# Token attention and packed linear layer of a deep transformer kernel put into one loop over batches

## The diff under test

The two last blocks become one loop of 12 iterations over batches, in which attention of batch i, its products of batch i - 1 and the linear layer of batch i - 3 stand side by side. Channels of one head are brought into adjacent rows (by permuted copies of Wq, Wk, and by loading Wm, bq and the head mask in 16 pieces each), so that the score products contract over 32 rows (four row tiles, 16 products a batch) and the value products write 32 rows each. The softmax's four VectorE operations and its exponential take a whole batch (128 x 2048) at once; the division comes after the value product, with the inverse sums spread and transposed. Normalising of rows goes from VectorE to GpSimd. Some loads of other layers share a semaphore with their neighbours now.

```diff
-            k.load(sp, "f0_w", wt[:, :, :], w["W"])
+            k.load(sp, "f0_out", wt[:, :, :], w["W"])
...
-            k.load(sp, "f1_gw", gw_whole[:, :, :], dram["f1_gw"])
+            k.load(sp, "f1_small", gw_whole[:, :, :], dram["f1_gw"])
...
 def load_token_attention(k, sp, dram, a):
-    for name in ("proj", "ones", "w", "brow", "bcol", "of_head", "of_pair"):
-        dst = a[name]
-        k.load(sp, "a3_consts", dst[tuple(slice(None) for _ in dst.shape)], dram["a3_" + name])
+
+    H, HJ = 16, 4
+    HD = P // H
+    k.load(sp, "a3_consts", a["proj"][:, :, :], dram["a3_proj"])
+    k.load(sp, "a3_consts", a["ones"][:, :], dram["a3_ones"])
+    k.load(sp, "a3_consts", a["w"][:, :, :], dram["a3_w"][:, 0:3, :])
+    k.load(sp, "a3_consts", a["brow"][:, :, :], dram["a3_brow"])
+    k.load(sp, "a3_consts", a["bm"][:, :], dram["a3_bcol"])
+    k.load(sp, "a3_consts", a["value_head"][:, :], dram["a3_of_pair"][:, 0, 0:HJ])
+    wm, bcol, of_head = (dram["a3_" + name].rearrange(how, h=H) for name, how in (
+        ("w", "(d h) n o -> h d n o"), ("bcol", "(d h) n -> h d n"), ("of_head", "(d h) n -> h d n")))
+    for h in range(H):
+        rows = slice(HD * h, HD * (h + 1))
+        k.load(sp, "a3_consts", a["wm"][rows, :], wm[h, :, 3, :])
+        k.load(sp, "a3_consts", a["bq"][rows, :], bcol[h])
+        k.load(sp, "a3_consts", a["key_head"][rows, :], of_head[h, :, HJ * (h // HJ):HJ * (h // HJ + 1)])
...
+        for n in range(2):
+            k.nc.scalar.copy(a["wqk"][:, n, :].rearrange("p (h d) -> p h d", h=16), by_head(a["w"][:, n, :]))
+        k.nc.scalar.copy(a["bk"][:, :].rearrange("p (h d) -> p h d", h=16), by_head(a["brow"][:, 0, :]))
...
-def token_attention(k, dram, a):
+def token_attention_and_packed_linear(k, dram, a, f3, out):
...
+    T_BANK, Q_BANK, PV_BANK, OUT_BANK = 4, 5, 6, 7
...
+        ITERATIONS = range(NB + 4)
...
+            def query_rows(b):
+                pool.wait_ge(k.rstd_ready, NB * 6 + b + 1)
+                after_first(pool, S["q_ready"], b - 1)
+                nc.gpsimd.tensor_scalar(k.xn[:, b % 2, :], k.x[:, b, :], k.meanvar[:, b, 0:1], k.rstd[:, b:b + 1],
+                                        ALU.subtract, ALU.mult).then_inc(k.xn_ready, 1)
+            def linear_rows(b):
+                k.row_rstd(pool, link, 7, b)
+                pool.wait_ge(k.rstd_ready, NB * 7 + b + 1)
+                after_first(pool, F["xt_ready"], b - 1)
+                nc.gpsimd.tensor_scalar(rows[:, b % 2, :].rearrange("p (s r) -> p r s", s=NIB),
+                                        k.x[:, b, :].rearrange("p (r s) -> p r s", s=NIB), k.meanvar[:, b, 0:1],
+                                        k.rstd[:, b:b + 1], ALU.subtract, ALU.mult).then_inc(F["rows_ready"], 1)
+            query_rows(0)
+            query_rows(1)
+            for i in ITERATIONS:
+                if i + 2 < NB:
+                    query_rows(i + 2)
+                if 0 <= i - 2 < NB:
+                    linear_rows(i - 2)
...
+            def scores(b):
+                pe.wait_ge(S["q_copied"], b + 1)
+                after_first(pe, S["shifted"], b)
+                for t in range(T):
+                    for j in range(J):
+                        part = slice(ROW * j, ROW * (j + 1))
+                        last = mm(ps[:, j, t * P:(t + 1) * P], q[part, b % 2, t * P:(t + 1) * P],
+                                  spread_k[part, b, :, :].rearrange("p h k -> p (h k)"), start=True, stop=True)
+                last.then_inc(S["s_ready"], 1)
+            def turn(b, t):
+                n = T * b + t
+                if t == 0:
+                    pe.wait_ge(S["exp_ready"], b + 1)
+                after_first(pe, S["pt_copied"], n)
+                for j in range(J):
+                    last = nc.tensor.transpose(ps[:, T_BANK, j * P:(j + 1) * P],
+                                               prob[:, b % 2, j, t, :, :].rearrange("p h k -> p (h k)"), k.ident[:, :])
+                last.then_inc(S["pt_ready"], 1)
+            def turn_inverse(b):
+                pe.wait_ge(S["inv_spread"], b + 1)
+                pe.wait_ge(S["q_copied"], min(b + 2, NB))
+                for t in range(T):
+                    last = nc.tensor.transpose(ps[:, Q_BANK, t * P:(t + 1) * P],
+                                               inv_wide[:, t, :], k.ident[:, :])
+                last.then_inc(S["it_ready"], 1)
+            def attend(b):
+                pe.wait_ge(S["pt_copied"], T * (b + 1))
+                after_first(pe, S["o_ready"], b)
+                for j in range(J):
+                    last = mm(ps[ROW * j:ROW * (j + 1), PV_BANK, :],
+                              spread_v[:, b, j, :, :].rearrange("p h d -> p (h d)"), probT[:, b % 2, j, :],
+                              start=True, stop=True)
+                last.then_inc(S["pv_ready"], 1)
+            def output(b):
+                pe.wait_ge(S["o_ready"], b + 1)
+                after_first(pe, F["out_copied"], b - 1)
+                mm(ps[:, OUT_BANK, :], wm[:, :], o[:, :], start=True, stop=True).then_inc(S["out_ready"], 1)
+            def turn_rows(b):
+                pe.wait_ge(F["rows_ready"], b + 1)
+                after_first(pe, F["out_copied"], b)
+                pe.wait_ge(S["added"], min(b + 2, NB))
+                k.transpose4(OUT_BANK, rows[:, b % 2, :]).then_inc(F["xt_ready"], 1)
+            def linear(b):
+                pe.wait_ge(F["xt_copied"], b + 1)
+                for j in range(C):
+                    last = mm(ps[:, OUT_BANK, :], xT[:, b % 2, j, :], wt[:, j, :], start=j == 0, stop=j == C - 1)
+                last.then_inc(F["out_ready"], 1)
...
+            query(0)
+            pe.wait_ge(S["spread"], 3)
+            query(1)
+            for i in ITERATIONS:
+                if 0 <= i - 1 < NB:
+                    turn(i - 1, 0)
+                    turn_inverse(i - 1)
+                    turn(i - 1, 1)
+                    turn(i - 1, 2)
+                    if i + 1 < NB:
+                        query(i + 1)
+                    turn(i - 1, 3)
+                    attend(i - 1)
+                if i + 1 < NB:
+                    scores(i + 1)
+                if 0 <= i - 3 < NB:
+                    turn_rows(i - 3)
+                    linear(i - 3)
+                if 0 <= i - 1 < NB:
+                    output(i - 1)
...
+            def spread_inverse(b):
+                act.wait_ge(S["inv_ready"], b + 1)
+                after_first(act, S["it_ready"], b)
+                nc.scalar.copy(inv_wide[:, :, :].rearrange("p t (j d) -> p (t j) d", d=HD),
+                               inv[:, b % 2, :, :, :].rearrange("p t j h -> p (t j h)").unsqueeze(2)
+                               .to_broadcast([P, T * H, HD])).then_inc(S["inv_spread"], 1)
+            def turned(b, t):
+                act.wait_ge(S["pt_ready"], T * b + t + 1)
+                if t == 0:
+                    after_first(act, S["pv_ready"], b - 1)
+                nc.scalar.copy(probT[:, b % 2, :, t * P:(t + 1) * P],
+                               ps[:, T_BANK, :].rearrange("p (j n) -> p j n", j=J)).then_inc(S["pt_copied"], 1)
+            def inverse_turned(b):
+                act.wait_ge(S["it_ready"], b + 1)
+                after_first(act, S["o_ready"], b)
+                nc.scalar.copy(invT[:, :], ps[:, Q_BANK, :]).then_inc(S["it_copied"], 1)
...
+            query(1)
+            for i in ITERATIONS:
+                if 0 <= i - 1 < NB:
+                    spread_inverse(i - 1)
+                    turned(i - 1, 0)
+                    inverse_turned(i - 1)
+                    turned(i - 1, 1)
+                    turned(i - 1, 2)
+                    if i + 1 < NB:
+                        query(i + 1)
+                    turned(i - 1, 3)
+                if i < NB:
+                    act.wait_ge(S["shifted"], i + 1)
+                    p = prob[:, i % 2, :, :, :, :].rearrange("p j t h k -> p (j t h k)")
+                    nc.scalar.activation(p, p, ACT.Exp, scale=scale).then_inc(S["exp_ready"], 1)
+                if 0 <= i - 3 < NB:
+                    b = i - 3
+                    act.wait_ge(F["xt_ready"], b + 1)
+                    after_first(act, F["out_ready"], b - 1)
+                    nc.scalar.copy(xT[:, b % 2, :, :].rearrange("p c t -> p (c t)"), ps[:, OUT_BANK, :])\
+                      .then_inc(F["xt_copied"], 1)
+                    act.wait_ge(F["out_ready"], b + 1)
+                    after_first(act, F["added"], b - 1)
+                    nc.scalar.copy(y[:, b % 2, :], ps[:, OUT_BANK, :]).then_inc(F["out_copied"], 1)
...
+            def shift(b):
+                s = ps[:, 0:J, :].rearrange("p j (n k) -> p (j n) k", k=NK)
+                dve.wait_ge(S["s_ready"], b + 1)
+                link(nc.vector.tensor_reduce(top[:, :], s, AX.X, ALU.max))
+                after_first(dve, S["pt_ready"], T * (b - 1))
```

(212 more changed lines are left out.)

86 lines of the change are left out of this document (6 added, 80 removed).

## The computation

```
q = conv1x1(query, Wq, bq); k = conv1x1(ctx, Wk, bk); v = conv1x1(ctx, Wv, bv)
k = einsum('bdn,nk->bdk', k, proj_k); v = einsum('bdn,nk->bdk', v, proj_v)   # 32 keys
q, k, v = reshape each to (b, HD=8, H=16, -1)          # channel = 16 * d + h
prob = softmax(einsum('bdhn,bdhk->bhnk', q, k) / 8 ** 0.5, axis=-1)
x = conv1x1(einsum('bhnk,bdhk->bdhn', prob, v).reshape(b, 128, -1), Wm, bm)
```

## Where the time went without the edit

| quantity | value |
|---|---|
| time, median of 3 | 1399.69 us (1395.42 to 1403.47) |
| span of the profiled execution | 1396.9 us |
| TensorE busy | 1260.3 us (90%) |
| VectorE busy | 927.6 us (66%) |
| GpSimd busy | 503.8 us (36%) |
| ScalarE busy | 425.8 us (30%) |
| autocorrelation, from its first instruction | about 1089 to 1208 us |
| scaled linear layer | about 1208 to 1248 us |
| token attention | about 1248 to 1374 us |
| packed linear layer, with the last store | about 1374 to 1397 us |

### Its profile

One profiled execution on the slowest core, in us unless ns is written; L12 is line 12 of the kernel. 1 busy time (PEld: TensorE's weight loads), 2 busy tenths in 40 slices (PEclk: granted clock), 3 DMA queues, 4 the chain that ended last, 5 costly groups with the idle time before them and its releaser, 6 DMA issues. The chain is left out here.

```text
span 1396.9 us, 16940 instructions
## 1 busy us (share of the span) xinstructions
PE 1260.3 (90%) x5528; PEld 883.3 (63%) x5528; DVE 927.6 (66%) x1623; ACT 425.8 (30%) x1107; POOL 503.8 (36%) x451
## 2 busy tenths in 40 slices
PE   5995789889999999999999999759999799788986
PEld 4852486467777777777777777546788455344443
DVE  5249775477677767777767777645555588565885
ACT  4132302113323233232332323336231344203443
POOL 3212554454443434444344342103111024443550
PEclk9998998999999999999999999979999999987998
DMA  5000013010100101010100100032000300000001
GB/s 220 0 0 0 1 36 139 23 46 31 33 29 31 30 30 31 29 38 23 38 30 23 38 23 1 0 147 97 0 0 1 124 1 1 0 0 0 1 1 60
DMA packets 21207, 47.36 MB, mean 34 GB/s; under 512 B 3937, under 2 KB 4706, under 8 KB 19618
## 3 DMA queue, kind: packets, MB, share of 16 engines
q1 hardware_dynamic: 21154, 46.69, 9.8%
HBM read 44.59 MB, written 2.10 MB: 33 GB/s over the span
## 5 line engine op out<-in xcount | busy, mean ns | idle before, releaser
L779 POOL TENSOR_TENSOR a_qT<-a_turned 128x512 f32<-128x512 f32 x64 | 81.5, 1273 | 271.2 <-DVE a_turned L998 271.2
L937 ACT ACTIVATE a_prob<-ps,a_bias 128x128 f32<-128x128 f32 x256 | 90.4, 365 | 174.8 <-DVE a_bias L1027 174.8
L39 PE MATMUL ps<-a_wo,a_oT 128*128 (+1 forms) x256 | 112.6, 440 | 10.7 <-DVE a_oT L51 10.7
L1020 DVE COPY_PREDICATED ps<-a_hidden,a_fill 128x512 f32<-128x512 int32 x64 | 71.7, 1120 | 66.1 <-issue 65.5
L39 PE MATMUL ps<-a_xT,a_wq 128*128 128x512 f32 x256 | 112.1, 438 | 0.2 <-DVE a_xT L51 0.2
L41 PE MATMUL ps<-a_wo,a_oT 128*128 (+1 forms) x256 | 102.3, 400 | 0.0
L41 PE MATMUL ps<-a_xT,a_wq 128*128 128x512 f32 x256 | 101.7, 397 | 0.0
L40 PE MATMUL ps<-a_xT,a_wq 128*128 128x512 f32 x256 | 101.7, 397 | 0.0
L40 PE MATMUL ps<-a_wo,a_oT 128*128 (+1 forms) x256 | 101.3, 396 | 0.0
L879 PEld LDWEIGHTS ps<-a_kT,a_qT 128*128 128x128 f32 x512 | 66.5, 193 | 41.4 <-issue 38.7
L121 POOL TENSOR_SCALAR varpe<-meanvar 128x1 f32<-128x1 f32 x64 | 28.8, 450 | 163.9 <-DVE meanvar L116 163.9
(11 more groups left out here) (308 smaller groups left out, 3069.6 us busy)
## 6 DMA issues: line engine op xcount, KB each, us to landing
a_piece<-in_a_wq SPq DMA_DIRECT2D x32, 256.0 KB, 2.6
a_piece<-in_a_wo SPq DMA_DIRECT2D x32, 256.0 KB, 3.0
f_whole<-in_f_w SPq DMA_DIRECT2D x6, 1024.0 KB, 5.4
ctxT<-in_ctxT SPq DMA_DIRECT2D x2, 1024.0 KB, 7.8
x<-in_x SPq DMA_DIRECT2D x8, 256.0 KB, 11.4
f_w<-in_f_w SPq DMA_DIRECT2D x2, 1024.0 KB, 7.5
a_wk<-in_a_wk SPq DMA_DIRECT2D x8, 256.0 KB, 2.7
a_wv<-in_a_wv SPq DMA_DIRECT2D x1, 2048.0 KB, 12.9
```

What stands on the lines that cost most here:

```text
L39: nc.tensor.matmul(out, weights[HI], moving[HI], start=first, stop=False)
L779: nc.gpsimd.tensor_tensor(dst, turned[:, slot, 0, :], turned[:, slot, 1, :], ALU.add)\
L937: nc.scalar.activation(prob[:, slot, h, :], ps[:, S_BANK, h * P:(h + 1) * P], ACT.Exp, bias=bias[:, slot, h:h + 1], scale=scale, accum_out ...
L1020: nc.vector.copy_predicated(scores, hidden[:, b, :].unsqueeze(1).to_broadcast([P, R, P]), fill[:, :].unsqueeze(1).to_broadcast([P, R, P])) ...
```

## Expected

It took a load stall in autocorrelation and a merged loop paced at 14 us an iteration between a 12 us ring and TensorE's 12.5 to 17 us; 1399.7 + 15 - 2 gave about 1413 us, range 1394 to 1430.

## Measured

Run time stayed within half a per cent, up by 0.31%.

The changed kernel takes 1404.3 us (median; 1400.91 to 1412.24) against 1401.01 us of the kernel before in the same runs. The ratio is 1.0031, 95% interval 1.0016 to 1.0046: slower by about 4 us, where 13 us were forecast.

The account below looks back on a forecast made before the run.

Parts of the forecast that it names:

- The stall: Autocorrelation: 48 small loads at 0.36 us, 17 us, start the first context projection about 16 us later; little given back, +15 us.
- The iteration of the merged loop: Last two layers merged: one batch's iteration taken as 14 us, an estimate, about 2 us more a batch than before.
- TensorE's own sequence: Merged loop: rounds, value products (3.6 us), scores (3.6) and linear layer (4 us) in program order, 12.5 to 17 us.
- the ring of transposes, exponential, sum, division and output product: Merged loop: dependent work, transposes and copies 5.6 us, exponential 1.9, sum 2.3, inverse and division 1, output product: 12 us.
- The fill and drain: Merged loop: one or two pipeline fills more than before, given no size of their own.
- the forecast of -2 us: Last two layers: 14 us more in the loop and extra fills, against most of the 20 us linear layer saved.
- The case named for the other side: Row tiles fully overlap, iteration 12 us, saving 15 us; loads faster or half the stall recovered; near 1391 us (faster: 0.17).
- VectorE set the pace before: Attention in the last two layers before the change: a batch takes 12.2 us, set by VectorE.

## Looking back

### Why the forecast had the direction and not the size

The kernel became slower by 0.31% (1.0016 to 1.0046), about 4 us, because of the waiting on loads in a layer that the change doesn't otherwise touch. TensorE's first context projection in autocorrelation waits for every load on one semaphore, the change adds 48 small ones to it, and that stretch became 12.9 us longer, while the merged loop made the last two layers 8.5 us shorter. Both signs are shown by runs: with the loads on a semaphore of their own, awaited only where the merged loop starts, the kernel took 1396.08 us, a ratio to the kernel before of 0.9961 (0.9937 to 0.9986), so the rest of the change is a gain; with nothing but the 48 loads added, the kernel before went to 1410.81 us, 1.0090 (1.0066 to 1.0114).

**The stall, forecast at +15 us: right in mechanism, 2 us too large.** The forecast counted the loads at 0.36 us each, 17 us, and let the projection start 16 us later with little given back. The last load did leave 16.5 us later (23.90 us after the block's first load instead of 7.44), but the projection came only 10.97 us later. In effect the forecast took the last load to land as long after its issue as before. Before, it was issued at 1097.01 us and released TensorE at 1103.82, 6.8 us later, with the DMA engines 100% busy in between on the block's larger loads; the last of the small ones, issued at 1112.97 with the DMA engines 3% busy, released it at 1114.29, after 1.3 us. The size of the load issued last doesn't explain it: before it was 256 KB, but with the small loads on a semaphore of their own the last load that TensorE awaited was one of 1 KB, issued at 1098.01 us, and the projection started 6.8 us later too. Which of the loads on the semaphore landed last the profile only infers. Nothing was given back, as forecast, and about 2 us came on top: the first products ran at half the clock after the long wait (2.29 us at 0.50 instead of 1.25 us at 1.00), and three new copies on ScalarE stand in the same chain. That 5 us less and 3 us more than forecast left a miss of only 2 us is luck.

The Trainium skill, on the page "DMA: Bandwidth & Descriptors", section "Rules for kernel authors", says to issue a transfer early and wait on its semaphore late. These traces agree on the second half: the 48 loads were issued over 100 us ahead of their first use, and the shared semaphore made TensorE wait for them at once, for 12.94 us.

**The iteration of the merged loop, forecast at 14 us: this is the step that failed.** TensorE's own sequence was put at 12.5 to 17 us, by how far row tiles overlap, and with 14 us it was to set the pace. The trace has 12.05 us on average, below even that range, and 11.6 us at full clock. What sets the pace is the ring of transposes, exponential, sum, division and output product, forecast at 12 us: the chain of work that ended last, followed back from the kernel's end, runs along it, and in one iteration (1346.65 to 1358.25 us) TensorE stands 0.79 us ahead of the output product, until the division is done. TensorE's sequence fits beside the ring because the four head groups run side by side: 16 score products in 1.17 us and 4 value products in 1.07 us. With all four made to use the same rows they took 3.83 and 3.62 us, the iteration 17.8 us and the kernel 1459.09 us, part of that by a lower clock (0.77 over the seven iterations, 0.90 in the changed kernel). So the overlap, assumed in part, was nearly full: seven iterations took 84.4 us where 7 x 14 = 98 were forecast, 13.6 us less. The Trainium skill, on the page "TensorEngine Tiling (Array Packing)", section "Theoretical Speedup", gives up to 4x for 32 rows or columns. Here it is 3.3x for the scores (3.83 / 1.17) and 3.4x for the values (3.62 / 1.07).

**The fill and drain: sized too small.** The two layers took 148.1 us before, and the forecast of -2 us leaves 146.1 - 7 x 14 = 48.1 us outside the seven iterations. They took 55.3 us: 23.8 until the first exponential, most of it with TensorE at 1.2 GHz (a granted clock of 0.57 on average), and 31.5 from the start of the eighth and last one on. So 13.6 us less in the iterations and 7.1 us more around them made -8.5 us where -2 was forecast. The case named for the other side, an iteration of 12 us that saves 15 us, came true in the iteration and gave about half of the saving for this reason.

**Where the gain came from, and where the expected gain of the softmax went.** Cut at the first exponential of the first and of the eighth batch (1269.34 and 1351.47 us before, 1285.40 and 1369.76 after), the two layers took 20.6, 82.1 and 45.4 us before and 23.8, 84.4 and 31.5 us after. The fill grew by 3.2 us, as the first maximum and subtraction now take a whole batch (2.29 us each instead of 0.69), the stretch between, in which the first two batches had followed each other faster before (10.7 us, the others 12.2), by 2.3 us, and the whole gain, 13.9 us, lies behind the eighth batch's first exponential: the linear layer runs inside the iterations now, where it had taken about 20 us behind the attention.

Operations on a whole batch are shorter than four on its tiles (2.27 us against 4 x 0.66 for the maximum), yet a batch took 12.2 us before and takes 12.05 now. The forecast had VectorE set the pace before, and the trace doesn't show that. Six batches of the kernel before (start and end, length, busy us (x instructions) of TensorE, its weight loads, VectorE, ScalarE and GpSimd, granted clock, DMA share, GB/s), the maximum in them (busy us, mean ns, idle us ahead of it and what ended it), and one iteration of the kernel after:

```profile
1284.69:1357.68 72.99, 65.44 (x216) 30.50 (x215) 61.86 (x120) 34.02 (x60) 43.16 (x46) 1.00 0.00 1
```

```profile
L2005 DVE TENSOR_REDUCE a_top<-ps 128x16 f32<-128x512 f32 x24 | 15.9, 663 | 9.1 <-PE ps L1917 9.1
```

```profile
1346.65:1358.25 11.60, 8.43 (x72) 4.63 (x72) 10.40 (x11) 6.91 (x11) 3.83 (x4) 1.00 0.07 24
```

Before, TensorE was busy 65.4 of 73.0 us and VectorE 61.9, and VectorE waited 9.1 us for TensorE's scores ahead of its maxima. Now TensorE, with its short products, is busy 8.4 of 11.6 us even with the linear layer, but one batch's exponential, sum and division stand in a row with the next batch's transposes, and that ring takes as long as a batch did before.

Left open: why half of the executions with the separate semaphore, and only four of the changed kernel's 20, had a mean clock under 0.945. In the one profiled with the separate semaphore the clock was 0.56 from the eighth exponential on, and that stretch took 36.6 us instead of 31.5; what makes the clock fall there wasn't tried.

### What to carry to other kernels

A semaphore that counts several loads makes its first waiter wait for the last of them: when loads are added, look for who waits first and for what, not only for who reads the data. Price a chain of small loads by when the last one lands and not by when it is issued, and compare that with when the last one landed before: behind large transfers it was 6.8 us, on idle DMA engines 1.3 us. For a merged loop, add up each engine's sequence and the ring of dependences, take the longer one, and count fill and drain as a term of its own: here it was 55 us of 140.

### What the runs showed of the hardware

Loads of 8 partitions leave SyncE every 0.34 us, and the last one released its waiter 1.3 us after its issue, with the DMA engines 3% busy. Behind the block's larger loads TensorE went on 6.8 us after the last awaited load was issued, whether that was 256 KB (before, DMA engines 100% busy meanwhile) or 1 KB (separate semaphore, 70%). After 12.94 us without a product TensorE went on at half its clock, after 1.96 us at full clock. Products in 32-row and 32-column tiles overlapped 3.3 and 3.4 times, one kind right behind the other (1347.81 after 1346.81 + 1.07), with no gap to see between them. Normalising 128x512 took 2.08 us on GpSimd and 2.55 us with the columns reordered, against 0.61 us on VectorE before; in the drain, where TensorE has nothing else to do, that is on the path.

The timeline of the kernel after, at its end:

```profile
1391.27 2.52 POOL L1906 TENSOR_SCALAR f_rows<-x,meanvar,rstd 128x512 f32<-128x512 f32 x1
...
1393.85 0.66 PE L134 MATMUL ps<-ident,f_rows 128*128 128x128 f32 x4 [2.60 <-POOL f_rows L1906]
```

TensorE waits for the last batch's rows for 2.60 us.
